# Repeated numbers held in pairs instead of fours, beside one-hot operations on VectorE

### What is the reference?

```python
# layer 0: plain sum; 1: by edge type (2 kinds); 2: weighted by edge_sim, twice; 3: plain sum + GRU
agg = jax.ops.segment_sum(x[src], dst, num_segments=x.shape[0])
...
msg = jnp.where((edge_types == 0)[:, None], m_data, m_ctrl)
...
edge_sim = _l2norm(edge_attr, axis=1) @ q
msgs = x[src] * edge_sim[:, None]
...
msg = src_h + edge_embed[jnp.clip(edge_type, 0, NUM_EDGE_TYPES)]
...
x = _layernorm(x + layer(x), axis=-1)      # after each of the four
```

### What was edited?

A constant `W = 2` takes the place of the 4 in every repeat and every group. The copies that repeat a number write two of it instead of four, and the comparing and multiplying operations view their rows as 64 groups of 2 (26 for the rows of 52) instead of 32 groups of 4 (13). The number of elements that these operations read and write, their types and their order stay as they were.

```diff
+W = 2
...
-        kq = sb("kq", [B, T, 4], BF16)
+        kq = sb("kq", [B, T, W], BF16)
-        fq = sb("fq", [B, 2, 7, JM, 4], BF16)
+        fq = sb("fq", [B, 2, 7, JM, W], BF16)
-        rq = sb("rq", [B, JM, 4], BF16)
+        rq = sb("rq", [B, JM, W], BF16)
...
-                nc.scalar.copy(fq[:, n % 2, ALL:, 0:w, :], f_bf[:, :, AT[n]:AT[n + 1]].unsqueeze(3).to_broadcast([B, 4, w, 4]))\
+                nc.scalar.copy(fq[:, n % 2, ALL:, 0:w, :], f_bf[:, :, AT[n]:AT[n + 1]].unsqueeze(3).to_broadcast([B, 4, w, W]))\
...
-                        nc.scalar.copy(fields(b, h), slots[:, 0:6, b % 2, batch.start:batch.stop].unsqueeze(3).to_broadcast([128, 6, len(batch), 4]))
+                        nc.scalar.copy(fields(b, h), slots[:, 0:6, b % 2, batch.start:batch.stop].unsqueeze(3).to_broadcast([128, 6, len(batch), W]))
...
-                                       row.unsqueeze(3).to_broadcast([B, n, JS[c], 4])))
+                                       row.unsqueeze(3).to_broadcast([B, n, JS[c], W])))
...
-                step(v.tensor_copy(rq[:, 0:w, :], rank[:, cols].unsqueeze(2).to_broadcast([B, w, 4])))
+                step(v.tensor_copy(rq[:, 0:w, :], rank[:, cols].unsqueeze(2).to_broadcast([B, w, W])))
...
-                    last = v.tensor_tensor(rhs[:, lo:hi, 0:w, :].rearrange("p f t (a b) -> p f t a b", b=4),
-                                           quads(one, 4).unsqueeze(1).to_broadcast([B, hi - lo, w, KEYS // 4, 4]),
-                                           fq[:, c % 2, lo:hi, 0:w, :].unsqueeze(3).to_broadcast([B, hi - lo, w, KEYS // 4, 4]), ALU.mult)
+                    last = v.tensor_tensor(rhs[:, lo:hi, 0:w, :].rearrange("p f t (a b) -> p f t a b", b=W),
+                                           quads(one, 4).unsqueeze(1).to_broadcast([B, hi - lo, w, KEYS // W, W]),
+                                           fq[:, c % 2, lo:hi, 0:w, :].unsqueeze(3).to_broadcast([B, hi - lo, w, KEYS // W, W]), ALU.mult)
...
-                    hot = hots(h, batch).rearrange("p k t (a b) -> p k t a b", b=4)
-                    numbers = iota1[:, :].rearrange("p (a b) -> p a b", b=4).unsqueeze(1).unsqueeze(1).to_broadcast([128, 3, nt, 32, 4])
-                    field = fields(b, h).unsqueeze(3).to_broadcast([128, 6, nt, 32, 4])
+                    hot = hots(h, batch).rearrange("p k t (a b) -> p k t a b", b=W)
+                    numbers = iota1[:, :].rearrange("p (a b) -> p a b", b=W).unsqueeze(1).unsqueeze(1).to_broadcast([128, 3, nt, 128 // W, W])
+                    field = fields(b, h).unsqueeze(3).to_broadcast([128, 6, nt, 128 // W, W])
```

More of the change, by code:

```diff
@@ L277, in fields @@
         def fields(b, h):
-            first, second = (len(a) * 24 for a in batches(b))
-            return fb[:, b % 2, h * first:first + h * second].rearrange("p (k s f) -> p k s f", k=6, f=4)
+            first, second = (len(a) * 6 * W for a in batches(b))
+            return fb[:, b % 2, h * first:first + h * second].rearrange("p (k s f) -> p k s f", k=6, f=W)
         def edge_dram(a, c, k):
@@ L528, in spread @@
                     act.wait_ge(S["rhs_ready"], n - 1)
-                nc.scalar.copy(fq[:, n % 2, ALL:, 0:w, :], f_bf[:, :, AT[n]:AT[n + 1]].unsqueeze(3).to_broadcast([B, 4, w, 4]))\
+                nc.scalar.copy(fq[:, n % 2, ALL:, 0:w, :], f_bf[:, :, AT[n]:AT[n + 1]].unsqueeze(3).to_broadcast([B, 4, w, W]))\
                     .then_inc(S["fq_done"], 1)
                 act.wait_ge(S["sims_done"], n + 1)
-                nc.scalar.copy(fq[:, n % 2, 0:ALL, 0:w, :], sim3[:, n % 2, :, 0:w].unsqueeze(3).to_broadcast([B, 3, w, 4]))\
+                nc.scalar.copy(fq[:, n % 2, 0:ALL, 0:w, :], sim3[:, n % 2, :, 0:w].unsqueeze(3).to_broadcast([B, 3, w, W]))\
                     .then_inc(S["fq_done"], 1)
@@ L1139, in quads @@
             def quads(a, n):
-                return a.rearrange("p t (a b) -> p t a b", b=4)
+                return a.rearrange("p t (a b) -> p t a b", b=W)
             def rank_chunk(c):
@@ L1148, in rank_chunk @@
                 step(v.tensor_tensor(quads(found[:, 0:w, :], 4), quads(one, 4),
-                                     tab_s[:, c % 2, :].rearrange("p (a b) -> p a b", b=4).unsqueeze(1).to_broadcast([B, w, KEYS // 4, 4]), ALU.mult))
+                                     tab_s[:, c % 2, :].rearrange("p (a b) -> p a b", b=W).unsqueeze(1).to_broadcast([B, w, KEYS // W, W]), ALU.mult))
                 step(v.tensor_reduce(r1_t[:, 0:w], found[:, 0:w, :], AXX, ALU.add))
                 step(v.tensor_tensor(rank[:, cols], r0_t[:, 0:w], r1_t[:, 0:w], ALU.add))
-                step(v.tensor_copy(rq[:, 0:w, :], rank[:, cols].unsqueeze(2).to_broadcast([B, w, 4])))
+                step(v.tensor_copy(rq[:, 0:w, :], rank[:, cols].unsqueeze(2).to_broadcast([B, w, W])))
                 if c:
                     dve.wait_ge(S["routed"], c)
-                v.tensor_tensor(quads(lanes[:, 0:w, :], 4), iota_bf[0:B, :].rearrange("p (a b) -> p a b", b=4).unsqueeze(1).to_broadcast([B, w, 32, 4]),
-                                rq[:, 0:w, :].unsqueeze(2).to_broadcast([B, w, 32, 4]), ALU.is_equal)
+                v.tensor_tensor(quads(lanes[:, 0:w, :], 4), iota_bf[0:B, :].rearrange("p (a b) -> p a b", b=W).unsqueeze(1).to_broadcast([B, w, 128 // W, W]),
+                                rq[:, 0:w, :].unsqueeze(2).to_broadcast([B, w, 128 // W, W]), ALU.is_equal)
                 dve.wait_ge(S["fq_done"], 2 * (c + 1))
                 for lo, hi in ((0, ALL), (ALL, 7)) if w == JM else [(f, f + 1) for f in range(7)]:
-                    last = v.tensor_tensor(rhs[:, lo:hi, 0:w, :].rearrange("p f t (a b) -> p f t a b", b=4),
-                                           quads(one, 4).unsqueeze(1).to_broadcast([B, hi - lo, w, KEYS // 4, 4]),
-                                           fq[:, c % 2, lo:hi, 0:w, :].unsqueeze(3).to_broadcast([B, hi - lo, w, KEYS // 4, 4]), ALU.mult)
+                    last = v.tensor_tensor(rhs[:, lo:hi, 0:w, :].rearrange("p f t (a b) -> p f t a b", b=W),
+                                           quads(one, 4).unsqueeze(1).to_broadcast([B, hi - lo, w, KEYS // W, W]),
+                                           fq[:, c % 2, lo:hi, 0:w, :].unsqueeze(3).to_broadcast([B, hi - lo, w, KEYS // W, W]), ALU.mult)
                 last.then_inc(S["rhs_ready"], 1)
@@ L1168, in one_hot_chunk @@
                 v.tensor_tensor(quads(oh[c % 2][:, 0:w, :], 4),
[L1169 to L1172, removed]
+                                iota_bf[0:B, 0:KEYS].rearrange("p (a b) -> p a b", b=W).unsqueeze(1).to_broadcast([B, w, KEYS // W, W]),
+                                key4.to_broadcast([B, w, KEYS // W, W]), ALU.is_equal).then_inc(S["oh_ready"], 1)
+                step(v.tensor_tensor(quads(le[:, 0:w, :], 4), kbp[:, c, :].rearrange("p (a b) -> p a b", b=W).unsqueeze(1).to_broadcast([B, w, JP // W, W]),
+                                     key4.to_broadcast([B, w, JP // W, W]), ALU.is_equal))
                 step(v.tensor_tensor(le[:, 0:w, :], le[:, 0:w, :], earlier[:, 0:w, :], ALU.mult))
@@ L1187, in hot_block @@
                         dve.wait_ge(S["hot_used"], turn - 1)
-                    hot = hots(h, batch).rearrange("p k t (a b) -> p k t a b", b=4)
-                    numbers = iota1[:, :].rearrange("p (a b) -> p a b", b=4).unsqueeze(1).unsqueeze(1).to_broadcast([128, 3, nt, 32, 4])
-                    field = fields(b, h).unsqueeze(3).to_broadcast([128, 6, nt, 32, 4])
+                    hot = hots(h, batch).rearrange("p k t (a b) -> p k t a b", b=W)
+                    numbers = iota1[:, :].rearrange("p (a b) -> p a b", b=W).unsqueeze(1).unsqueeze(1).to_broadcast([128, 3, nt, 128 // W, W])
+                    field = fields(b, h).unsqueeze(3).to_broadcast([128, 6, nt, 128 // W, W])
                     v.tensor_tensor(hot[:, ALL:SRC + 1], numbers, field[:, ALL:SRC + 1], ALU.is_equal).then_inc(S["hot_all"], 1)
                     dve.wait_ge(S["hot_all"], turn + 1)
-                    last = v.tensor_tensor(hot[:, LO:HI + 1], hot[:, ALL].unsqueeze(1).to_broadcast([128, 3, nt, 32, 4]), field[:, LO:HI + 1], ALU.mult)
+                    last = v.tensor_tensor(hot[:, LO:HI + 1], hot[:, ALL].unsqueeze(1).to_broadcast([128, 3, nt, 128 // W, W]), field[:, LO:HI + 1], ALU.mult)
                     last.then_inc(S["hot_full"], 1)
```

### Where does the old version spend its time?

The page is one execution under the profiler, slowest core; times in us unless marked ns, Lnnn a source line. Parts: engine busy times, 40 slices in busy tenths (PEclk is TensorE's granted clock), DMA queues, the critical chain, the costliest instruction groups (busy, mean ns, idle before and its releaser), DMA issues.

```text
span 1385.8 us, 24347 instructions
## 1 busy us (share of the span) xinstructions
PE 1163.8 (84%) x9944; PEld 870.8 (63%) x9944; DVE 778.5 (56%) x931; ACT 605.8 (44%) x2314; POOL 153.5 (11%) x163
## 2 busy tenths in 40 slices
PE   0135888888898887759689999999999999999994
PEld 0014676776676665547566777777777777766763
DVE  5589999999999999988362001211000042223343
ACT  4664898889898888747311100000000000023232
POOL 1021232322222222123000000000000000000000
PEclk9757899989899999989989999999999999999997
DMA  5532665666666645236635565468888888744430
GB/s 123 114 79 98 186 233 193 223 191 233 187 220 200 233 160 214 109 132 234 241 95 167 176 194 181 144 213 288 308 287 305 295 298 301 230 147 136 140 98 19
DMA packets 130975, 264.24 MB, mean 191 GB/s; under 512 B 18997, under 2 KB 77535, under 8 KB 127833
## 3 DMA queue, kind: packets, MB, share of 16 engines
q1 hardware_dynamic: 126499, 252.87, 54.6%
q10 hardware_dynamic: 4334, 9.39, 2.9%
HBM read 180.63 MB, written 81.60 MB: 189 GB/s over the span
## 4 chain that ended last, share of the span: by engine, by line
PE 50%; DVE 39%; ACT 6%; issue 3%; DMA 2%; SPq 0%; DVEq 0%; ACTq 0%
PE banks L951 39%; DVE arena L1193 8%; DVE arena L1191 8%; DVE arena L1159 6%; DVE arena L1224 4%; DVE arena L1155 2%; DVE r_t L1150 2%; PE banks L872 2%; PE banks L764 1%; DMA sim_sum<-arena 1%; PE banks L818 1%; ACT countsT L505 1%; ACT arena L518 1%; DVE arena L1148 1%; DVE arena L1168 1%
## 5 line engine op out<-in xcount | busy, mean ns | idle before, releaser
L951 PE MATMUL banks<-arena 125*128 125x375 bf16 (+3 forms) x2600 | 422.9, 323 | 6.1 <-DVE arena L1259 4.6
L951 PEld LDWEIGHTS banks<-arena 125*128 125x128 bf16 (+1 forms) x2600 | 297.3, 115 | 126.8 <-issue 4.0
L744 PE MATMUL banks<-arena 128*128 128x375 bf16 x650 | 223.1, 357 | 88.3 <-issue 29.9
L518 ACT CAST arena<-banks 128x750 bf16<-128x750 f32 (+1 forms) x225 | 167.5, 745 | 87.5 <-PE banks L747 74.8
L627 ACT COPY arena<-banks 128x375 f32<-128x375 f32 (+1 forms) x48 | 17.8, 423 | 350.6 <-PE banks L951 350.6
L747 PE MATMUL banks<-arena 128*128 128x125 bf16 x650 | 154.2, 237 | 0.0
L746 PE MATMUL banks<-arena 128*128 128x125 bf16 x650 | 154.1, 237 | 0.0
L722 PE MATMUL gx<-arena 125*128 125x364 bf16 x425 | 81.8, 351 | 72.6 <-DVE arena L1159 72.5
L1191 DVE TENSOR_TENSOR arena<-iota,countsT 128x4992 bf16<-128x4992 bf16 (+2 forms) x50 | 137.9, 2759 | 3.2 <-PE cnt L751 3.2
L1193 DVE TENSOR_TENSOR arena<-arena,countsT 128x4992 bf16<-128x4992 bf16 (+2 forms) x50 | 137.9, 2758 | 1.7
L744 PEld LDWEIGHTS banks<-arena 128*128 128x128 bf16 x650 | 70.2, 108 | 106.3 <-issue 57.9
(11 more groups left out here) (233 smaller groups left out, 1525.5 us busy)
## 6 DMA issues: line engine op xcount, KB each, us to landing
arena<-sim_sum SPq DMA_DIRECT2D x50, 1562.5 KB, 6.7
arena<-count_all SPq DMA_DIRECT2D x50, 781.2 KB, 4.5
sim_sum<-arena SPq DMA_DIRECT2D x50, 562.5 KB, 2.8
arena<-in_edge_attr SPq DMA_DIRECT2D x24, 952.0 KB
count_all<-arena SPq DMA_DIRECT2D x25, 781.2 KB, 4.2
count_ctrl<-arena SPq DMA_DIRECT2D x25, 781.2 KB, 5.9
arena<-count_ctrl SPq DMA_DIRECT2D x25, 781.2 KB, 4.4
sim_sum<-arena SPq DMA_DIRECT2D x25, 437.5 KB, 2.5
```

Source lines behind the costliest of these rows:

```text
L518: nc.scalar.copy(st_c[b % 2][:, :, lo:hi, :], ps[:, 0:hi - lo, B:3 * B].rearrange("p c (m n) -> p m c n", n=B)).then_inc(S["set_out"], 1)
L744: nc.tensor.matmul(to[:, 0:3 * B].rearrange("p (k n) -> p k n", n=B), hot[:, SRC, i, :], hot[:, HI:CTL + 1, i, 0:B], start=first, stop=Fal ...
L951: last = nc.tensor.matmul(to[h][:, 0:HALF[h]].rearrange("p (b n) -> p b n", n=B), lhs, piece[:, lo:hi, r, :], start=(s == 0 and p3 == 0), ...
```

### How long did it take before?

| what | value |
|---|---|
| median of 3 runs | 1387.51 us |
| the profiled execution, its time and its span | 1387.62 us, 1385.8 us |
| PE, DVE, ACT, POOL busy | 1163.8, 778.5, 605.8, 153.5 us |
| chain that ended last | PE 50%, DVE 39%, ACT 6%, issue 3%, DMA 2% |
| busy on DVE over groups of four: L1191, L1193 | 137.9, 137.9 us |
| L1159, its four shapes (47.8, 36.8, 2.3, 2.1) | 89.0 us |
| L1155, L1148, L1168, L1171 (their 24 full chunks) | 31.0, 14.7, 14.6, 7.9 us |
| busy on ACT for the copies that repeat: L557 (three shapes), L529, L532 | 7.3, 5.6, 5.3, 9.8, 8.6 us |

### What happened to the run time?

Run time stayed within half a per cent, down by 0.2%.

In 14 runs of each kernel the median fell from 1388.37 us to 1385.37 us; the ratio is 0.998, with a 95% interval of 0.9973 to 0.9988. The profiled execution took 1385.61 us with a span of 1383.8 us, against 1387.62 and 1385.8 before. The changed kernel, measured once more in a second series, gave 0.9989 (0.998 to 0.9998): 1385.62 us against 1386.66. Most of the spread is in the kernel before, whose median was 1388.37, 1386.66 and 1387.34 us in three series. So the traces have to say what the gain is made of.

The account below looks back on a forecast made before the run. The prediction took VectorE as the bound of the build, busy 98.5 of 100 us. Its sum was 1387.5 - 1.0 (ranks) - 0.75 (keys) - 0.1 (smaller shapes) - 0.5 (ScalarE) = 1385.2 us; it predicted 1385.3 us, range 1381 to 1390.

Parts of the forecast that it names:

- The rate over pairs: VectorE's comparing and multiplying operations in the build: rate in groups of two stays, keeping some 433 us of busy time.
- The way to the other side: VectorE's grouped operations in the build fall to about 1.04 ns an element, adding 393 us, about 1780 us; chance a fifth.
- ScalarE hidden: ScalarE's repeating copies fall by roughly 8 us, nearly all behind VectorE; perhaps 0.5 us shows while the pipeline fills.
- Almost one for one: In the build, time that VectorE saves or loses moves the kernel's end almost by the same amount.

### Why was the prediction right, and what it missed?

The forecast was 1385.3 us, a gain of 2 to 2.5 us that is hardly more than what can be measured; 1385.37 us was measured, against 1388.37 before, and a second series gave 1385.62 against 1386.66. That the time was met to 0.1 us is luck in part. The forecast started from 1387.5 us, the median of three runs; the fourteen runs of the kernel before gave 1388.37, so its base was 0.9 us low, its gain of 2.2 us was 0.8 us short of the 3.0 measured, and the two cancel. In the second series the gain was only 1.0 us.

The stages named below are cut at the start of VectorE's multiplication with `tab_s` (L1148 before) in each of the 26 chunks of edges, and at SyncE's issue of the load of x (L382), which ends the part that differs: from there both kernels took 784 us.

**Main cause.** VectorE sets the pace of the build, 98.5 of 100 us busy, and its own repeating copies became shorter: the key copy by 0.74 us and the rank copy by 0.034 us in each chunk. From chunk 2 to 3 that is 0.78 us, and 0.71 us in the twenty chunks behind; the forecast had 0.75 us for the keys and 1.0 us for the ranks of all 26 chunks. With VectorE's repeats alone in pairs 0.78 and 0.67 us appear in the same two stages of the trace; with ScalarE's alone, none. These are readings of one execution each; the times of the two half kernels, 1386.64 and 1387.09 us, show no gain over the 1386.66 of the kernel before. That VectorE's time is paid one for one was shown large: four more rank copies in each chunk made the kernel take 1406.53 us, 19.2 us more than the kernel before in the same series and 21.0 us more than the changed one in the others, and in the twenty chunks each copy cost 0.224 us, its 0.19 us and the gap behind it.

**The rate over pairs: right.** The forecast said that operations in groups of two keep the rate of groups of four because two neighbours are still there in each operand. The 128x4992 comparison took 2758 ns in fours and 2758 ns in pairs, and 5359 ns in groups of one, where the kernel took 1756.23 us. The way to the other side that the forecast named, a fall to the float32 rate at some 1780 us, is real and lies one step further: it came with groups of one. The Trainium skill, in "Vector Engine (DVE) Microarchitecture Reference", section "Performance modes — why throughput varies by op and dtype", lets a two-source operation take two elements a cycle if all types have 2 bytes and every operand has an innermost step of 1 or -1 and more than one element innermost. This case agrees at both ends, with 2758 ns in pairs and 5359 ns in groups of one.

**ScalarE hidden: right in the middle, and mis-sized at the ends.** The forecast let ScalarE's repeating copies fall by about 8 us, with 0.5 us showing while the pipeline fills. They fell by 11.7 us, since the copies cost about 0.82 ns an element ((407 - 295) ns for 136 elements), which is more than the forecast took. In the twenty chunks from 3 to 23 none of it shows: with ScalarE's repeating copies made twice ScalarE was busy for 29.7 us more, 23.0 of them between 100 and 590 us of the span, and the twenty chunks took 463.85 us as against 463.81 in the changed kernel. But with ScalarE's repeats alone in pairs 0.92 us show at the ends, nearly twice the 0.5 of the forecast: 0.20 and 0.46 us before chunk 2, and 0.26 us behind the routing matmuls of chunk 23, where ScalarE stands between TensorE and the issue of the stores. That last place was no part of the forecast.

**"Almost one for one": it did not hold at the end of the build.** The trace has a lead of 3.19 us at chunk 23 and only 1.82 us at the load of x, the next point that both chains share. Only 1.49 us of the 3.19 are VectorE's copies; 0.41 us lay in the start of chunk 0, and 0.58 us in the routing matmuls between chunks 1 and 2 (4.76 us instead of 5.34). Behind chunk 23 the chain leaves VectorE: 17 routing matmuls, ScalarE's copies and dots, then SyncE's ordered queue with a load ahead of the stores, and from there 784 us to the end, the same before and after. The matmuls took 2.82 us before and 4.48 us after, at a granted clock of 1.00 and 0.62. Of the seven traces with groups of two or four, four had the long form (4.43 to 4.48 us) and three the short; this takes or gives 1.66 us, more than the 1.49 us that VectorE's copies are worth. The kernel with VectorE's repeats alone in pairs measured 1386.64 us, no better than 1386.66 before, although its trace is 1.5 us ahead by chunk 23 counted from chunk 0: its profiled run had the long form.

**What stays open.** The gain was 3.0 us in one series and 1.0 us in the other, and the terms of the trace give, without TensorE's clock, 1.49 us for VectorE's copies and 0.92 us for ScalarE's, 2.4 us together. The medians of the half kernels do not confirm these two terms: they show no gain, where even the smaller series has 1.0 us for both together. That the medians differ because of how often an execution has the long form was not shown, since only one execution of each series is traced; nor whether an earlier arrival makes the long form more likely. The routing matmuls between chunks 1 and 2 were shorter too, 4.34 to 5.23 us, in the four traces where ScalarE's copies are in pairs and made once, and took 5.34 us in the three where they are in fours or made twice. Whether ScalarE's shorter copies are the cause is open; if so, they are worth more than 0.92 us.

### What carries over to other kernels?

In this kernel a number that is compared or multiplied with a bf16 row on VectorE is best held twice, not once and not four times: the pair keeps two elements in the time of one, and each copy beyond it is paid by whoever writes it. Price such a change by the engine that sets the pace (here 0.78 us for one large key copy, 0.036 us a chunk for a small one), and look at the two ends of the pipeline apart, where other engines stand on the chain. When a gain is a fifth of a per cent, show it with stage lengths from the traces and with the cost multiplied by four or five, since the times of its halves will not.

### What did the runs show of the hardware that was not expected?

- Stepping to another repeated pair after every two elements costs nothing: 2758 ns for 4992 elements in 64 groups a row, the same as in 32. With a group of one the same line takes 5359 ns, 1.94 times as long.
- A two-source bf16 operation loses its double rate as soon as one operand is a single repeated element: 1072 ns against 612 ns for 884 elements with the two forms in one kernel.
- TensorE's clock can take back a small gain of another engine. The same 17 matmuls of 364 columns took 2.82 us at a granted clock of 1.00 (0.166 us each, the upper level, 2.4 GHz; records of 316 to 329 ns) and 4.48 us where the stretch averaged 0.62, most of them at the lower level of 1.2 GHz, since the median record is 508 ns. How long TensorE had been idle just ahead does not tell the two forms apart: 1.68 us ahead of this long one, 1.20 us ahead of the short one before the change, and 2.02 us ahead of the short one in the kernel with five rank copies.
- In the filling of the pipeline, with TensorE idle for 21.0 us before the change and 20.5 us after it just ahead of the 17 matmuls, they took 5.34 us in the kernel before at a granted clock of 0.50, and 4.76 us in the kernel after, where the record says 1.00 but the median matmul is still 508 ns. With VectorE's repeats alone in pairs they took 5.34 us at a recorded 1.00. There the recorded clock and the length of the matmuls do not go together.
